# A graph network on one core: counting in a stage of its own with one-hots laid out edge-innermost, the projection moved into the sort

## The chip, the cores and the metric

One core of a Trainium2 chip runs the kernel. The metric is the device time of one execution in microseconds; the kernel before was run three times, and its profile is of one further execution. In the profile PE is TensorE's matmuls, PEld its weight loads, DVE is VectorE, ACT ScalarE, POOL GpSimd and SP SyncE; a "q" behind such a name is that engine's own instruction queue.

## What is computed

Two graph layers on 12500 nodes of 256 values and 200000 edges (`src`, `dst`, 18 edge attributes). Layer 0 is attention over the edges of each node, layer 1 a sheaf-like diffusion on 4 values a node; each is followed by a residual and a layer norm.

```
qkv = x @ Wqkv + bqkv                      # q: 128, k: 128, v: 256 columns
qe = q[src] * SCALE + edge_attr @ Wq_rpe + bq_rpe
ke = k[dst] + edge_attr @ Wk_rpe + bk_rpe
attn = segment_softmax(sum_d(qe * ke), src)
x = layernorm(x + segment_sum(v[dst] * attn, src))
s = x @ W_r + b_r;  diff = s[dst] - s[src]
flow = scatter_add(dst, diff) + scatter_add(src, -diff)
x = layernorm(x + gelu(flow @ W_o + b_o))
```

## The kernel before, in words

Nodes lie in 98 blocks of 128 (`NB`, `P`). Edges are read in 98 chunks (`NCH`) of 128 x 16 (`CT`). The stages run one behind the other, each in a block of its own, at whose end all engines meet: `constants`, `project_and_count`, `place_nodes`, `sort_edges`, `attend`, `finish_attention`, `diffuse`, `finish`. Each engine runs its own written-out program; semaphores order them.

`project_and_count` does two things that share nothing but the loop. Counting: for each chunk VectorE compares the 16 edges of every partition with a row of numbers and writes two one-hots, `hot_p` (L247: place in the block, 16 x 128) and `hot_b` (L249: which block, 16 x 98), two buffers each; 16 matmuls (L275) add their products up in `count_ps`, so that it holds the number of edges of each source node. Projection: for each block of nodes SyncE loads x (L204), TensorE transposes it (L264), ScalarE copies it out of PSUM (L292), TensorE multiplies with `w` and adds the bias by a matmul of three bf16 parts (L281, L282), ScalarE copies q and k, v out (L303, L304) and its queue stores them (L306, L308). Behind the last load of x, SyncE writes blank records over the whole table `rec_dram` (L214, 30 transfers of 868 KB). Ahead of the loop VectorE splits the bias into its parts and makes the index arrays from `src` (L232 to L239).

`place_nodes` turns the counts into the first place of every node (`base`). `sort_edges` then finds for each edge its place in the order by source, 8 tiles of 128 edges (a group, `G`) at a time, two groups a chunk: TensorE transposes one-hots and looks up places in a running table (L545, L547, L558, L561), ScalarE copies the table and the transposed one-hot out of PSUM (L577, L579), VectorE ranks edges within a tile (L506, L526), builds the one-hots of the next group (L458, L462) and the 8 records of the group before (L469 to L492, the last of them the row numbers), and GpSimd scatters the records to `rec_dram`, one indirect DMA a tile (L591). After three scatters of a group GpSimd waits for the landing of the group before and frees its slot (`slot_free`, L596), for which VectorE waits ahead of L469. SyncE loads the edge attributes (L434) two groups ahead.

`attend` gathers k, v (`kv_dram`) and q (`q_dram`) by the sorted records; nothing reads these two earlier.

Of the kernel before, what the change touches and what calls it, by code (L numbers as in the profile page):

```python
# [13 lines left out]
BF16 = mybir.dt.bfloat16  # L14
# [4 lines left out]
P = 128  # L19
# [4 lines left out]
NB = -(-N // P)  # L24
# [107 lines left out]
def project_and_count(nc, k, c, x, src, dst, Wqkv, bqkv, e, q_dram, kv_dram, rec_dram, counts):  # L132

    w = k.sb("w", [P, 2, DH * 2 + DIM])
# [4 lines left out]
    bias_rows = k.sb("bias_rows", [3, DH * 2 + DIM], BF16)  # L139
    ones_bf = k.sb("ones_bf", [3, P], BF16)  # L140
    xs = k.sb("x", [P, 2, DIM])
    xT = k.sb("xT", [P, 2, DIM])
    q = k.sb("q", [P, 2, DH])
    kv = k.sb("kv", [P, 2, DH + DIM])
# [5 lines left out]
    hot_p = k.sb("hot_p", [P, 2, CT, P], BF16)  # L150
    hot_b = k.sb("hot_b", [P, 2, CT, NB], BF16)
    xT_ps = [k.ps(f"xT_ps{h}", [P, DIM]) for h in range(2)]
    qkv_ps = [k.ps(f"qkv_ps{h}", [P, DH * 2 + DIM]) for h in range(2)]
    count_ps = k.ps("count_ps", [P, NB])
    padded = k.sem("padded")
    weights_in = k.sem("weights_in")
# [3 lines left out]
    x_in = [k.sem(f"x_in{h}") for h in range(2)]  # L160
    transposed = k.sem("transposed")
    xT_copied = k.sem("xT_copied")
    projected = k.sem("projected")
    q_copied = k.sem("q_copied")
    kv_copied = k.sem("kv_copied")
    rows_out = [k.sem(f"rows_out{h}") for h in range(2)]
# [7 lines left out]
    with nc.Block() as block:  # L174
# [11 lines left out]
        def _(sp):  # L186
            edges = [(e["src"], src), (e["dst"], dst)]
            sp.dma_start(e["src"][:, 0:FULL, :], src[0:FULL * P * CT].rearrange("(c p j) -> p c j", p=P, j=CT)).then_inc(edges_in, 16)
            sp.wait_ge(padded, 5)
# [7 lines left out]
            sp.wait_ge(bias_step, 5)  # L197
            for n in range(3):
                sp.dma_start(bias_rows[n:n + 1, :], bias_parts[:, n]).then_inc(bias_placed, 16)

            def load(b, h, i, rows=P):

                need(sp, transposed, 2 * i + h - 1)
                sp.dma_start(xs[0:rows, h, :], x[bass.ds(b * P, rows), :]).then_inc(x_in[h], 16)  # L204
            load(0, 0, 0)
            load(1, 1, 0)
            with sp.Fori(1, NB // 2 - 1) as i:
                for h in range(2):
                    load(2 * i + h, h, i)
            load(NB - 2, 0, NB // 2 - 1)  # L210
            load(NB - 1, 1, NB // 2 - 1, NLAST)

            for n in range(BLANKS):
                sp.dma_start(rec_dram[n * P * BLANK:(n + 1) * P * BLANK, :].rearrange("(p r) w -> p r w", p=P),  # L214
                             blank[:, :, :]).then_inc(blanks_out, 16)
# [4 lines left out]
        def _(dve):  # L220
            nc.vector.memset(ones_bf[:, :], 1.0).then_inc(bias_step, 1)
            dve.wait_ge(weights_in, 32)
# [9 lines left out]
            nc.vector.tensor_copy(e["src_f"][:, :], flat).then_inc(index_step, 1)  # L232
# [5 lines left out]
            nc.vector.tensor_copy(e["at"][:, :], scratch[:, :])  # L238
# [13 lines left out]

        @block.tensor
        def _(pe):
            pe.wait_ge(weights_in, 32)
            pe.wait_ge(bias_placed, 48)
            nc.tensor.matmul(count_ps[:, :], c["zeros_bf"][:, :], c["zeros_bf"][:, 0:NB], start=True, stop=False)

# [1428 lines left out]
```

## Time and profile before

| what | us |
|---|---|
| median of three runs | 8791.88 |
| lowest, highest run | 8785.62, 8796.49 |
| span of the profiled execution | 8792.4 |
| PE, PEld busy in it | 6915.6, 4874.7 |
| DVE, ACT, POOL busy | 6168.4, 4114.4, 4863.4 |

The span runs from the first to the last instruction of the profiled execution and is its time. Busy times are sums over stages that work differently: what a change to one stage does is read from that stage's own rows.

### The profile page before, as it was taken

What the parts mean: (1) busy time and instruction counts of PE and PEld (TensorE: products, weight loads), DVE (VectorE), ACT (ScalarE), POOL (GpSimd) and SP (SyncE); (2) the same over time, 40 slices, a digit from 0 to 9 for tenths busy, and PEclk for the clock granted to TensorE, in tenths of its full rate; (3) what the DMA queues carried; (4) which work ended last, traced back from release to release, by engine and by line L of the source; (5) the groups of instructions that cost most, each with busy time, mean ns of one, the idle gap of its engine ahead of it and who ended that gap; (6) DMA issues with size and microseconds to landing.
All of it is one profiled execution on the core that took longest, in us unless ns stands there. A gap on an engine that the chain in (4) does not pass through costs nothing. (4 is left out here: it accounts for less than half of the span.)

```text
span 8792.4 us, 190402 instructions
## 1 busy us (share of the span) xinstructions
PE 6915.6 (79%) x41774; PEld 4874.7 (55%) x41775; DVE 6168.4 (70%) x21936; ACT 4114.4 (47%) x11767; POOL 4863.4 (55%) x4940
## 2 busy tenths in 40 slices
PE   7767777777748888888888888888468888888885
PEld 3345555555536666666666666666444444444443
DVE  9867777777757777777777777777745555555557
ACT  2223333333324444444444444444157777777773
POOL 0057777777754444444444444444057777777772
PEclk9966565656559999999999999999578888888887
DMA  3420000000014444444444444446221111111112
GB/s 96 156 69 19 19 19 19 19 19 19 19 42 129 131 132 131 132 132 132 131 132 132 131 131 132 132 133 128 61 12 14 14 14 14 14 14 14 14 14 61
DMA packets 653061, 631.60 MB, mean 72 GB/s; under 512 B 186600, under 2 KB 568143, under 8 KB 653008
## 3 DMA queue, kind: packets, MB, share of 16 engines
q0 software_dynamic: 211328, 358.86, 16.7%
q1 hardware_dynamic: 413456, 246.43, 10.4%
q10 hardware_dynamic: 28224, 25.70, 0.8%
q8 instruction: 22, 0.36, 0.0%
q14 instruction: 31, 0.25, 0.0%
HBM read 540.28 MB, written 90.16 MB: 72 GB/s over the span
## 5 line engine op out<-in xcount | busy, mean ns | idle before, releaser
L798 POOL DMA_INDIRECT attend_kv<-kv_dram,attend_rec x1680 | 1619.0, 964 | 1974.6 <-PE attend_sum_ps L1026 1449.2
L1364 POOL DMA_INDIRECT diffuse_far<-stalks_dram,diffuse_rec x1680 | 1673.5, 996 | 803.8 <-issue 510.1
L591 POOL DMA_INDIRECT records_dram<-sort_rec,sort_row x1564 | 1567.4, 1002 | 523.6 <-issue 487.2
L1477 PE MATMUL diffuse_flow_ps<-diffuse_placed,diffuse_dst_hot 128*128 128x392 f32 x3360 | 1648.3, 607 | 220.9 <-DVE diffuse_placed L1440 218.7
L1026 PE MATMUL attend_sum_ps<-attend_kv,attend_hot 128*128 128x272 f32 x3360 | 1281.5, 500 | 288.4 <-DVE attend_kv L904 217.2
L547 PE MATMUL sort_other_ps<-all_ident,sort_src_f 128*128 128x128 f32 x1568 | 670.0, 427 | 585.0 <-DVE sort_junk_r L506 575.0
L577 ACT ACTIVATE sort_table<-sort_table_ps 128x98 f32<-128x98 f32 x1568 | 395.7, 252 | 1456.0 <-PE sort_table_ps L558 1396.5
L561 PE MATMUL sort_first_ps<-sort_table,sort_hot_pT 128*128 128x98 f32 x3136 | 1048.1, 434 | 0.0
L1026 PEld LDWEIGHTS attend_sum_ps<-attend_kv,attend_hot 128*128 128x128 f32 x3360 | 643.7, 225 | 729.2 <-DVE all_sums L911 413.0
L1440 DVE SCALAR_TENSOR_TENSOR diffuse_placed<-all_row,diffuse_of,diffuse_differs 128x392 f32<-128x392 f32 x1680 | 1007.8, 620 | 0.1
L911 DVE TENSOR_TENSOR all_sums<-all_sums,attend_sum_ps 128x272 f32 x1680 | 728.5, 434 | 345.4 <-PE attend_sum_ps L1026 206.5
L819 ACT ACTIVATE attend_hot<-all_row,attend_rec 128x128 f32<-128x128 f32 x1680 | 513.7, 388 | 836.6 <-PE attend_sum_ps L1026 836.6
L561 PEld LDWEIGHTS sort_first_ps<-sort_table,sort_hot_pT 128*128 128x128 f32 x3136 | 795.2, 311 | 84.9 <-ACT sort_hot_pT L579 0.3
L547 PEld LDWEIGHTS sort_other_ps<-all_ident,sort_src_f 128*128 128x128 f32 x1568 | 306.0, 195 | 761.7 <-DVE sort_junk_r L506 717.7
L1477 PEld LDWEIGHTS diffuse_flow_ps<-diffuse_placed,diffuse_dst_hot 128*128 128x128 f32 x3360 | 572.6, 214 | 246.3 <-DVE diffuse_placed L1440 225.1
L1018 PE MATMUL attend_qk_ps<-attend_q,attend_hotT 128*128 128x128 f32 x3360 | 591.3, 275 | 0.0
L506 DVE SCALAR_TENSOR_TENSOR sort_junk_r<-sort_other_ps,sort_src_f,sorting_after 128x128 bf16<-128x128 f32 x1568 | 540.5, 345 | 64.6 <-PE sort_other_ps L547 52.0
L904 DVE TENSOR_TENSOR attend_kv<-attend_kv 128x512 f32<-128x512 f32 x840 | 574.1, 683 | 0.0
L1018 PEld LDWEIGHTS attend_qk_ps<-attend_q,attend_hotT 128*128 128x128 f32 x3360 | 517.9, 194 | 45.3 <-issue 4.2
L1421 DVE TENSOR_TENSOR diffuse_differs<-diffuse_far,diffuse_near 128x32 f32<-128x32 f32 x210 | 42.4, 202 | 703.9 <-DMA diffuse_far<-stalks_dram,diffuse_rec 703.9
L1376 ACT ACTIVATE diffuse_hot<-all_row,diffuse_rec 128x128 bf16<-128x128 f32 x1680 | 510.7, 389 | 44.0 <-DMA diffuse_rec<-records_dram 44.0
L1486 PEld LDWEIGHTS diffuse_near_ps<-diffuse_stalk_parts,diffuse_hotT 128*128 128x128 bf16 x1680 | 191.7, 114 | 605.0 <-issue 555.5
(237 smaller groups left out, 14220.1 us busy)
## 6 DMA issues: line engine op xcount, KB each, us to landing
attend_q<-queries_dram SPq DMA_DIRECT2D x1680, 64.0 KB
attend_kv<-kv_dram,attend_rec POOLq DMA_INDIRECT x1680
diffuse_far<-stalks_dram,diffuse_rec POOLq DMA_INDIRECT x1680
records_dram<-project_blank SPq DMA_DIRECT2D x30, 868.0 KB, 22.0
attend_rec<-records_dram SPq DMA_DIRECT2D x210, 124.0 KB
diffuse_rec<-records_dram SPq DMA_DIRECT2D x210, 124.0 KB
records_dram<-sort_rec,sort_row POOLq DMA_INDIRECT x1564
kv_dram<-project_kv ACTq DMA_DIRECT2D x98, 192.0 KB, 2.2
```

Of the source, the lines that this page charges most:

```text
L506: nc.vector.scalar_tensor_tensor(junk_r[:, j], other_ps[j % 2][:, :], src_f[:, h, j:j + 1], c["after"][:, :], ALU.is_equal, ALU.mult, accu ...
L547: nc.tensor.transpose(other_ps[j % 2][:, :], src_f[:, h, j:j + 1].to_broadcast([P, P]), c["ident"][:, :]).then_inc(turned, 1)
L561: nc.tensor.matmul(first_ps[j % 2][:, :], hot_pT[:, j % 2], table[:, j % 2], start=True, stop=True).then_inc(looked_up, 1)
L591: nc.gpsimd.indirect_dma_start(rec_dram[:, :], bass.IndirectOffsetOnAxis(ap=row[0:parts, h, j:j + 1], axis=0), rec[0:parts, h, j], None).t ...
L798: nc.gpsimd.indirect_dma_start(kv[:, turn.slot, t, 0:DH + DIM], None, kv_dram[:, :], bass.IndirectOffsetOnAxis(ap=rec[:, turn.slot, t, DST ...
L904: nc.vector.tensor_tensor(values, values, pair[:, :, DH + DIM:].unsqueeze(3).to_broadcast([P, 2, H, DV]), ALU.mult).then_inc(weighted, 1)
L911: nc.vector.tensor_tensor(into, into, sum_ps[t % 2][:, 0:SUM], ALU.add).then_inc(tile_added, 1)
L1018: last = nc.tensor.matmul(qk_ps[u % 2][:, w, 0:DH], hotT[:, turn.slot, t], q[:, t], start=False, stop=True)
L1026: nc.tensor.matmul(sum_ps[t % 2][:, 0:SUM], hot[:, past.slot, t], kv[:, past.slot, t, DH:], start=True, stop=True).then_inc(tile_summed, 1)
L1364: nc.gpsimd.indirect_dma_start(far[:, turn.slot, t], None, stalks_dram[:, :], bass.IndirectOffsetOnAxis(ap=rec[:, turn.slot, t, DST:DST + ...
L1440: nc.vector.scalar_tensor_tensor(placed[:, t], spread(c["row"][:, 0:NB], STALK), of[:, turn.slot, t:t + 1], over(differs[:, turn.slot, t], ...
L1477: nc.tensor.matmul(flow_ps[:, :, :], dst_hot[:, turn.slot, t], placed[:, t], start=False, stop=False).then_inc(tile_into, 1)
```

## The change

The stage is renamed `count_edges` and keeps the counting alone. Its one-hots are laid out with the edge as the innermost axis, compared with a wide constant `row_wide`, in which each number stands 16 times in a row; the counting matmuls read them with a step of 16 elements. Three index copies go from VectorE to ScalarE. SyncE issues the blank records ahead of the weights. The weights `w`, `bias_rows` and `ones_bf` live on into the sort. There, chunk i also projects block i of the nodes, in five pieces on TensorE (`project_at`: after which tile of which group), in two halves of 256 columns through one PSUM tile, with single buffers for x, its transpose, q and k, v; ScalarE copies at three places and issues the two stores. SyncE loads a block of x ahead of each chunk's attributes. The diff, cut to its core:

```diff
-def project_and_count(nc, k, c, x, src, dst, Wqkv, bqkv, e, q_dram, kv_dram, rec_dram, counts):
+def count_edges(nc, k, c, src, dst, Wqkv, bqkv, e, proj, rec_dram, counts):
...
-    hot_p = k.sb("hot_p", [P, 2, CT, P], BF16)
-    hot_b = k.sb("hot_b", [P, 2, CT, NB], BF16)
+    row_wide = k.sb("row_wide", [P, P, CT], BF16)
+    hot_p = k.sb("hot_p", [P, 2, P, CT], BF16)
+    hot_b = k.sb("hot_b", [P, 2, NB, CT], BF16)
...
             sp.dma_start(e["src"][:, 0:FULL, :], src[0:FULL * P * CT].rearrange("(c p j) -> p c j", p=P, j=CT)).then_inc(edges_in, 16)
+            sp.dma_start(bias[:, :], bqkv.rearrange("(a n) -> a n", a=1)).then_inc(bias_in, 16)
             sp.wait_ge(padded, 5)
             for to, of in edges:
                 sp.dma_start(to[0:LAST_P, NCH - 1, 0:LAST_T],
                              of[FULL * P * CT:E].rearrange("(p j) -> p j", j=LAST_T)).then_inc(edges_in, 16)
-            sp.dma_start(w[:, :, :], Wqkv.rearrange("(a p) n -> p a n", p=P)).then_inc(weights_in, 16)
-            sp.dma_start(bias[:, :], bqkv.rearrange("(a n) -> a n", a=1)).then_inc(weights_in, 16)
             sp.dma_start(e["dst"][:, 0:FULL, :], dst[0:FULL * P * CT].rearrange("(c p j) -> p c j", p=P, j=CT)).then_inc(edges_in, 16)
-            ... (bias rows, the loads of x)
             for n in range(BLANKS):
                 sp.dma_start(rec_dram[n * P * BLANK:(n + 1) * P * BLANK, :].rearrange("(p r) w -> p r w", p=P),
                              blank[:, :, :]).then_inc(blanks_out, 16)
+            sp.dma_start(proj["w"][:, :, :], Wqkv.rearrange("(a p) n -> p a n", p=P)).then_inc(weights_in, 16)
+            sp.wait_ge(bias_step, 5)
+            for n in range(3):
+                sp.dma_start(proj["bias_rows"][n:n + 1, :], bias_parts[:, n]).then_inc(bias_placed, 16)
...
+            nc.vector.tensor_copy(row_wide[:, :, :], spread(c["row_bf"][:, :], CT)).then_inc(index_step, 1)
+            dve.wait_ge(bias_in, 16)
...
-                    nc.vector.tensor_tensor(hot_p[:, h], over(c["row_bf"][:, :], CT),
-                                            spread(at_bf[:, bass.ds(g * CT, CT)], P), ALU.is_equal).then_inc(hot_ready, 1)
-                    nc.vector.tensor_tensor(hot_b[:, h], over(c["row_bf"][:, 0:NB], CT),
-                                            spread(of_bf[:, bass.ds(g * CT, CT)], NB), ALU.is_equal).then_inc(hot_ready, 1)
+                    nc.vector.tensor_tensor(hot_p[:, h], row_wide[:, :, :], over(at_bf[:, bass.ds(g * CT, CT)], P),
+                                            ALU.is_equal).then_inc(hot_ready, 1)
+                    nc.vector.tensor_tensor(hot_b[:, h], row_wide[:, 0:NB, :], over(of_bf[:, bass.ds(g * CT, CT)], NB),
+                                            ALU.is_equal).then_inc(hot_ready, 1)
...
                     for j in range(CT):
-                        last = nc.tensor.matmul(count_ps[:, :], hot_p[:, h, j], hot_b[:, h, j], start=False, stop=False)
+                        last = nc.tensor.matmul(count_ps[:, :], hot_p[:, h, :, j], hot_b[:, h, :, j], start=False, stop=False)
...
+            act.wait_ge(edges_in, 64)
+            nc.scalar.activation(e["src_f"][:, :], flat, ACT.Copy)
+            act.wait_ge(index_step, 3)
+            nc.scalar.activation(e["at"][:, :], scratch[:, :], ACT.Copy)
+            nc.scalar.activation(e["of"][:, :], scratch2[:, :], ACT.Copy)
...
 def sort_edges(...)
+            def load_nodes(b, rows=P):
+                need(sp, x_turned, b)
+                sp.dma_start(xs[0:rows, :], x[bass.ds(b * P, rows), :]).then_inc(x_in, 16)
...
             with sp.Fori(1, FULL) as i:
+                load_nodes(i)
                 load(i, i)
...
+            def project(b, n):
+                if n == 0:
+                    pe.wait_ge(x_in, 16 * b + 16)
+                    need(pe, half_copied, 2 * b)
+                    for a in range(2):
+                        last = nc.tensor.transpose(node_ps[:, 0, a * P:(a + 1) * P], xs[:, a * P:(a + 1) * P], c["ident"][:, :])
+                    last.then_inc(x_turned, 1)
+                    return
+                half, a = divmod(n - 1, 2)
+                cols = slice(half * DIM, (half + 1) * DIM)
+                if n == 1:
+                    pe.wait_ge(x_copied, b + 1)
+                if n == 3:
+                    pe.wait_ge(q_copied, b + 1)
+                    pe.wait_ge(half_copied, 2 * b + 1)
+                nc.tensor.matmul(node_ps[:, 1], xT[:, a * P:(a + 1) * P], proj["w"][:, a, cols], start=(a == 0), stop=False)
+                if a == 1:
+                    nc.tensor.matmul(node_ps[:, 1], proj["ones_bf"][:, :], proj["bias_rows"][:, cols], start=False, stop=True).then_inc(projected, 1)
+            project_at = {(0, 1): 0, (0, 5): 1, (0, 7): 2, (1, 3): 3, (1, 5): 4}
...
+                        if (h, j) in project_at:
+                            project(i, project_at[h, j])
...
+                        if (h, j) == (0, 3):
+                            act.wait_ge(x_turned, i + 1)
+                            need(act, projected, 2 * i)
+                            nc.scalar.activation(xT[:, :], node_ps[:, 0], ACT.Copy).then_inc(x_copied, 1)
+                        elif (h, j) == (1, 1):
+                            act.wait_ge(projected, 2 * i + 1)
+                            need(act, rows_out, 32 * i)
+                            nc.scalar.activation(q[:, :], node_ps[:, 1, 0:DH], ACT.Copy, scale=SCALE).then_inc(q_copied, 1)
+                            nc.scalar.activation(kv[:, 0:DH], node_ps[:, 1, DH:], ACT.Copy).then_inc(half_copied, 1)
+                            act.wait_ge(q_copied, i + 1)
+                            act.dma_start(q_dram[bass.ds(i, 1), :, :].rearrange("a p d -> p (a d)"), q[:, :]).then_inc(rows_out, 16)
+                        elif (h, j) == (1, 7):
+                            act.wait_ge(projected, 2 * i + 2)
+                            nc.scalar.activation(kv[:, DH:], node_ps[:, 1], ACT.Copy).then_inc(half_copied, 1)
+                            act.wait_ge(half_copied, 2 * i + 2)
+                            act.dma_start(kv_dram[bass.ds(i * P, P), :], kv[:, :]).then_inc(rows_out, 16)
             rounds(act, NCH, body)
+            act.wait_ge(rows_out, 32 * NB)
```

## Rows read from the trace of the kernel before

**Rows 1.** Stretches: length, then busy time (instructions) by engine, clock, DMA share, GB/s.

```profile
core 0: us, PE busy (x) PEld busy (x) DVE busy (x) ACT busy (x) POOL busy (x), PEclk, DMA share, GB/s
29.00:411.00 382.00, 327.73 (x2229) 162.81 (x2229) 382.00 (x196) 100.00 (x288) 0.00 (x0) 1.00 0.33 107
411.00:470.00 59.00, 3.16 (x23) 1.61 (x23) 0.38 (x1) 1.57 (x5) 0.04 (x1) 0.57 0.98 401
...
479.00:499.00 20.00, 14.97 (x93) 11.02 (x94) 17.98 (x108) 7.68 (x36) 0.37 (x1) 0.76 0.04 10
499.00:2561.00 2062.00, 1457.92 (x7751) 1181.40 (x7750) 1482.61 (x9892) 651.76 (x3100) 1566.91 (x1564) 0.62 0.09 19
```

**Rows 2.** Groups of instructions, 0 to 415 us: busy, mean ns | idle before, releaser.

```profile
L247 DVE TENSOR_TENSOR project_hot_p<-sorting_row_bf,project_at_bf 128x2048 bf16<-128x2048 bf16 x98 | 224.3, 2288 | 0.0
L281 PE MATMUL project_qkv_ps<-project_w,project_xT 128*128 128x512 f32 x392 | 192.0, 613 | 0.0
L249 DVE TENSOR_TENSOR project_hot_b<-sorting_row_bf,project_of_bf 128x1568 bf16<-128x1568 bf16 x98 | 175.3, 1789 | 0.0
L275 PE MATMUL project_count_ps<-project_hot_b,project_hot_p 128*128 128x98 bf16 x1568 | 88.4, 208 | 58.3 <-DVE project_hot_b L249 58.3
...
L264 PE MATMUL project_xT_ps<-all_ident,project_x 128*128 128x128 f32 x196 | 43.2, 303 | 0.9 <-DMA project_x<-in_x_dram 0.9
L282 PE MATMUL project_qkv_ps<-project_bias_rows,project_ones_bf 3*128 3x512 bf16 x98 | 37.7, 385 | 0.0
L292 ACT ACTIVATE project_xT<-project_xT_ps 128x256 f32<-128x256 f32 x98 | 37.6, 383 | 113.6 <-issue 52.4 <-ACT project_kv L304 40.2 <-PE project_xT_ps L264 20.9
...
L237 DVE CAST project_of_bf<-project_scratch 128x1568 bf16<-128x1568 int32 x1 | 1.0, 970 | 0.0
```

**Rows 3.** Timeline, start of the program: start us, duration us, instruction [idle before].

```profile
12.19 0.39 SPq L195 DMA_DIRECT2D sorting_dst<-in_dst_dram  x1
...
22.36 0.98 DVE L232 CAST sorting_src_f<-sorting_src 128x1568 f32<-128x1568 int32 x1 [4.78 <-DMA sorting_dst<-in_dst_dram]
...
28.69 2.29 DVE L247 TENSOR_TENSOR project_hot_p<-sorting_row_bf,project_at_bf 128x2048 bf16<-128x2048 bf16 x1
```

**Rows 4.** Timeline, end of the first stage.

```profile
400.02 48.10 SPq L214 DMA_DIRECT2D records_dram<-project_blank  x29
...
409.59 1.79 DVE L249 TENSOR_TENSOR project_hot_b<-sorting_row_bf,project_of_bf 128x1568 bf16<-128x1568 bf16 x1
...
420.24 0.25 ACT L311 ACTIVATE sorting_counts<-project_count_ps 128x98 f32<-128x98 f32 x1 [1.34 <-issue]
...
469.99 0.72 PE L344 MATMUL place_within<-sorting_counts,sorting_before 128*128 128x98 f32 x2 [55.40 <-PEq L174]
```

**Rows 5.** Timeline inside the counting loop, one chunk's burst and one DMA issue.

```profile
200.26 0.38 ACTq L306 DMA_DIRECT2D queries_dram<-project_q  x1
...
204.52 0.90 PE L275 MATMUL project_count_ps<-project_hot_b,project_hot_p 128*128 128x98 bf16 x16 [0.54 <-DVE project_hot_b L249]
```

**Rows 6.** Waits of GpSimd, 490 to 2570 us: us in total, times, longest.

```profile
POOL records_dram L591 <- issue: 487.2, 1537, 1.8
POOL records_dram L591 <- DVE sort_row L492: 28.5, 1, 28.5
POOL records_dram L591 <- DMA records_dram<-sort_rec,sort_row: 7.9, 26, 0.3
```

**Rows 7.** Waits of VectorE, 480 to 2545 us.

```profile
DVE sort_place_i L469 <- POOLq L596: 485.4, 193, 4.3
```

**Rows 8.** Timeline inside the sort, around one hand-over from VectorE to GpSimd.

```profile
1505.46 0.15 DVE L492 TENSOR_TENSOR sort_row<-sort_row_hi,sort_row_pt 128x8 int32<-128x8 int32 x1
...
1509.43 0.95 POOL L591 DMA_INDIRECT records_dram<-sort_rec,sort_row  x1 [0.31 <-issue]
1510.68 1.21 POOL L591 DMA_INDIRECT records_dram<-sort_rec,sort_row  x1 [0.30 <-issue]
```

**Rows 9.** Instructions on one PSUM tile of attend: duration ns min/median/max.

```profile
L1061 PE MATMUL attend_node_ps<-attend_lastsT,attend_hot x3360: 179/263/395, 2631.7 to 6174.3; 128*128 128x17 f32 x198
L1073 PE MATMUL attend_node_ps<-attend_maxima_row,attend_hotT x3360: 190/263/376, 2637.6 to 6179.9; 128*128 128x16 f32 x198
```

More of the change, by code:

```diff
@@ L138, in project_and_count @@
     bias_parts = k.sb("bias_parts", [1, 3, DH * 2 + DIM], BF16)
[L139 to L144, printed above, removed]
     blank = k.sb("blank", [P, BLANK, REC])
@@ L149, in project_and_count @@
     of_bf = k.sb("of_bf", [P, NCH * CT], BF16)
-    hot_p = k.sb("hot_p", [P, 2, CT, P], BF16)
-    hot_b = k.sb("hot_b", [P, 2, CT, NB], BF16)
-    xT_ps = [k.ps(f"xT_ps{h}", [P, DIM]) for h in range(2)]
-    qkv_ps = [k.ps(f"qkv_ps{h}", [P, DH * 2 + DIM]) for h in range(2)]
+    row_wide = k.sb("row_wide", [P, P, CT], BF16)
+    hot_p = k.sb("hot_p", [P, 2, P, CT], BF16)
+    hot_b = k.sb("hot_b", [P, 2, NB, CT], BF16)
     count_ps = k.ps("count_ps", [P, NB])
     padded = k.sem("padded")
+    bias_in = k.sem("bias_in")
     weights_in = k.sem("weights_in")
@@ L159, in project_and_count @@
     edges_in = k.sem("edges_in")
[L160 to L166, printed above, removed]
     blanks_out = k.sem("blanks_out")
@@ L254, in _, with body @@
         def _(pe):
-            pe.wait_ge(weights_in, 32)
-            pe.wait_ge(bias_placed, 48)
             nc.tensor.matmul(count_ps[:, :], c["zeros_bf"][:, :], c["zeros_bf"][:, 0:NB], start=True, stop=False)
-            def turn(g, h, i):
-                pe.wait_ge(x_in[h], 16 * i + 16)
-                need(pe, xT_copied, g - 1)
-                for a in range(2):
-                    last = nc.tensor.transpose(xT_ps[h][:, a * P:(a + 1) * P], xs[:, h, a * P:(a + 1) * P], c["ident"][:, :])
-                last.then_inc(transposed, 1)
-            turn(0, 0, 0)
-            def body(i, last_round):
+            def body(i):
                 for h in range(2):
-                    g = 2 * i + h
-                    if not (last_round and h == 1):
-                        turn(g + 1, 1 - h, i + h)
-                    pe.wait_ge(hot_ready, 2 * g + 2)
+                    pe.wait_ge(hot_ready, 2 * (2 * i + h) + 2)
                     for j in range(CT):
-                        last = nc.tensor.matmul(count_ps[:, :], hot_p[:, h, j], hot_b[:, h, j], start=False, stop=False)
+                        last = nc.tensor.matmul(count_ps[:, :], hot_p[:, h, :, j], hot_b[:, h, :, j], start=False, stop=False)
                     last.then_inc(counted, 1)
-                    pe.wait_ge(xT_copied, g + 1)
-                    need(pe, kv_copied, g - 1)
-                    for a in range(2):
-                        nc.tensor.matmul(qkv_ps[h][:, :], xT[:, h, a * P:(a + 1) * P], w[:, a], start=(a == 0), stop=False)
-                    nc.tensor.matmul(qkv_ps[h][:, :], ones_bf[:, :], bias_rows[:, :], start=False, stop=True).then_inc(projected, 1)
-            rounds_ahead(pe, NB // 2, body)
+            rounds(pe, NCH // 2, body)
             nc.tensor.matmul(count_ps[:, :], c["zeros_bf"][:, :], c["zeros_bf"][:, 0:NB], start=False, stop=True).then_inc(all_counted, 1)
@@ L406, in sort_edges @@
     table_ps = k.ps("table_ps", [P, NB])
+    xs = k.sb("x", [P, DIM])
+    xT = k.sb("xT", [P, DIM])
+    q = k.sb("q", [P, DH])
+    kv = k.sb("kv", [P, DH + DIM])
+    node_ps = k.ps("node_ps", [P, 2, DIM])
+    x_in = k.sem("x_in")
+    x_turned = k.sem("x_turned")
+    x_copied = k.sem("x_copied")
+    projected = k.sem("projected")
+    q_copied = k.sem("q_copied")
+    half_copied = k.sem("half_copied")
+    rows_out = k.sem("rows_out")
     one_set = k.sem("one_set")
@@ L1640, in graph_network @@
             with ExitStack() as stage:
-                project_and_count(nc, Room(nc, stage, "project"), c, x, src, dst, Wqkv, bqkv, e, q_dram, kv_dram, rec_dram, counts)
+                count_edges(nc, Room(nc, stage, "count"), c, src, dst, Wqkv, bqkv, e, proj, rec_dram, counts)
             with ExitStack() as stage:
@@ L1644, in graph_network @@
             with ExitStack() as stage:
-                sort_edges(nc, Room(nc, stage, "sort"), c, e, edge_attr, base, rec_dram)
+                sort_edges(nc, Room(nc, stage, "sort"), c, e, edge_attr, base, rec_dram, x, proj, q_dram, kv_dram)
         packed = k.sb("packed", [1, ST // 4], I32)
```

50 lines of the change are left out of this document (9 added, 41 removed).

## The prediction

> **What bounds the kernel now.** First come the stretches of time, with each engine's busy time and the granted TensorE clock [rows 1]. The program runs its stages one behind the other, and the change touches the first 2561 us: a stage that projects and counts (29 to 411), a stretch in which almost nothing computes while the DMA engines are 98% busy (411 to 470), the start of the sort (479 to 499) and the sort (499 to 2561). The reader is to see that the bound differs: VectorE is busy for all 382 us of the first, DMA fills the second, and in the sort VectorE, TensorE and GpSimd are each at about 71 to 76%, so busy shares alone do not name its bound.
>
> The groups of instructions of the first stage [rows 2] show what VectorE's 382 us are: 98 one-hots of 2048 elements at 2288 ns and 98 of 1568 at 1789 ns. From the first one-hot's start at 28.69 [rows 3] to the last one's end at 409.59 + 1.79 = 411.38 [rows 4] is 382.7 us, 3.905 us a chunk. (The two durations add up to 4.08: neighbours overlap a little.) The timeline of the loop [rows 5] shows TensorE's 16 counting matmuls of a chunk as one burst of 0.90 us: it waits for the one-hots and never holds them up.
>
> The tail [rows 4]: SyncE issues the 30 writes that blank the record table only from 400 us on, behind the last load of x. They move 26 MB at about 400 GB/s [rows 1], and the next stage's first matmul starts at 469.99, 58.6 us after VectorE's last one-hot. The counts were ready at 420.5.
>
> For the sort I read the waits of GpSimd [rows 6]: 487.2 us ended by nothing that the profile shows, 7.9 us by a DMA. With the 1566.9 us busy [rows 1] that is 2062.0 of 2062 us: GpSimd is never kept waiting once started, and 1564 scatters in 2062 us, 1.318 us each or 10.55 us a group of 8, set the sort's pace. The waits of VectorE say the same from the other side [rows 7]: it stood 485.4 us, 193 times, for GpSimd to free a slot, 2.515 us a group. That is the room that the sort's other engines have. The timeline gives a second reserve [rows 8]: the rows of the next group are ready at 1505.61, and GpSimd comes to that group at 1509.43, 3.8 us later.
>
> **The change, part by part.**
>
> *One-hots.* The same elements are compared, but both inputs and the output now have 16-bit elements next to each other, where before one input stood still along the innermost axis. Between the two forms of [rows 2] one element costs (2288 - 1789)/480 = 1.04 ns. No row has a two-input 16-bit operation without a standing operand, so its price is bounded: from above by the rows as they are (no gain), from below by the one-input casts [rows 2], 1568 elements in 970 ns, which is just what 1789 ns becomes if half the elements' time goes (1789 - 784 x 1.04 = 974). I take half, since the cast shows VectorE passing two elements in that time. Saved per chunk: (1024 + 784) x 1.04 = 1.88 us; 98 chunks: 184 us. The loop becomes 2.02 us a chunk, 198 us in all. The Trainium skill (VectorE: DVE Perf Modes, "The perf-mode tier table") gives two-input operations on 16-bit SBUF data twice the single rate, 1224 ns for 2048 elements; by that figure the sum would be the same within 3 us.
>
> *TensorE's reads.* The 16 matmuls of a chunk now take weights and moving columns with a step of 32 bytes. Contiguous, the burst [rows 5] costs (0.90 - 0.208)/15 = 46 ns each. TensorE keeps up as long as one costs less than 2.02/16 = 126 ns. The nearest strided rows are far off: fp32 matmuls of 16 columns 36 bytes apart against 17 contiguous columns [rows 9]: median 263 ns both, minimum 190 against 179. So below: no cost (46 ns); above: 11 ns over 16 columns, 0.7 ns a column, 98 columns: 46 + 67 = 113 ns, still under 126. I take hidden. At the lower clock level, which the sort has for most of its time (mean 0.62, [rows 1]), 46 doubles to 92, and with the 67 it is 159 ns: then TensorE sets the pace (rival A).
>
> The Trainium skill (Advanced Engine Details and Errata, "Memory Cachelines") speaks against this layout: accesses that go to another 16-byte line each time pay a penalty. Here every element would. It gives no figure, and [rows 9] show next to none; it is rival A.
>
> *Start.* Three of seven index casts and shifts leave VectorE for ScalarE, 0.9 us each between starts (22.36 to 28.69 for seven, [rows 3]), 2.7 us; the load of dst goes out ahead of the weights, which I put at 0.5 us. Saved 3 us (1 to 5). The bias arithmetic and the new wide row constant fall into VectorE's wait for the edges (over at 22.36, [rows 3]); without that cover they would cost about 4 us. ScalarE's three copies hide behind the 198 us of counting.
>
> *Blanks.* They are now issued right behind dst at about 12 us, and at 401 GB/s [rows 1] need some 65 us, hidden behind 198 us of counting; the weights and the three bias rows queue behind them on SyncE and are needed only by the sort. If that cover were gone, the 59 us would come back. After VectorE's last one-hot remain a burst of 0.90, the closing matmul, the copy of the counts and the hand-over: 2.5 us for 58.6. Saved 56 us.
>
> *Projection in the sort.* Per chunk (two groups) TensorE gets, from [rows 2] divided by 98 and at full clock: 192.0/98 = 1.96 us of matmuls (same columns, in halves), 0.385 of bias, 0.44 of transposes: 2.79 us. At the sort's mean clock 2.79/0.62 = 4.5, at half clock throughout 5.6. The room is 2 x 2.515 = 5.03 us. ScalarE gets four copies of at most 0.383 and two DMA issues of 0.38 [rows 2, 5]: 2.3 us, and what is queued behind them is the table copy that TensorE's next tile waits for; ScalarE is busy only 652 of 2062 us [rows 1], so most of it lies in its own gaps. In the first stage, busier, TensorE had clock 1.00, in the sort 0.62 [rows 1]; a sort with more matmuls should not have less. I take it as hidden: cost 0 in steady state. The 98 loads of x go through SyncE ahead of each pair of edge loads, waiting for the transposes of the block before, which are done a whole group earlier. GpSimd's queue gets nothing. The stores of q and kv (256 KB a chunk) share the DMA engines with the scatters, at a 9% share; GpSimd asks for the previous group's landing after three scatters, and that wait was last in 26 cases, never beyond 0.3 us [rows 6]. Cost 0 to 20 us, taken as 0.
>
> What is not hidden is the first chunk: GpSimd's first scatter waits for group 0 once, for VectorE's row numbers [rows 6], and all five pieces of projection come before its rows are ready. Between 0 and 6 us; taken 3.
>
> *Sum.* The profiled span is 8792.4 us, 0.5 above the median of the runs, so it needs no correction. 8792.4 - 184 - 3 - 56 + 3 = **8552 us**.
>
> **The rivals.**
>
> *A: TensorE sets the pace of counting.* With reads at 159 ns, a chunk takes 2.55 us instead of 2.02: 98 x 0.53 = 52 us back, 8604. For it: the projection's matmuls leave the stage, and in the sort TensorE had the lower level for most of the time [rows 1]. Against: [rows 9].
>
> *B: the sort becomes bound by the TensorE and ScalarE chain.* If 4.5 us on TensorE and half of ScalarE's 2.3 all lie on the path, 5.65 - 5.03 = 0.6 us a chunk: 61 us, 8613; with GpSimd's waits for the stores' traffic, the same place and order of size. Against: much of the additions overlaps VectorE's own 8 us a group.
>
> *C: the one-hots gain nothing* (the comparison keeps its 1.04 ns an element). 8552 + 184 = 8736. For it: no row shows the gain for two inputs.
>
> *D, the other side: the projection is wholly additive in the sort at half clock.* 5.6 + 2.3 = 7.9 a chunk, 2.87 above the room: 281 us, 8833, slower. It decides from 240/98 = 2.45 us a chunk above the room, that is from 7.5 us of added chain.
>
> **How the numbers follow.** The likeliest case is the sum, with 64%, and a range of its own of 8530 to 8580: the start, the first chunk, and 195 groups of GpSimd at 0.1 us either way, because its scatters lengthen to 1.2 us in places [rows 8] by what runs beside them. A gets 14%, B 12%, C 5%, D 5%. The range for 8 in 10 reaches over A and B, whose costs are the least known: 8525 to 8645. Beyond lie C, D and the far end of A. A change of 0.2% (18 us) is about the least that a measurement of this kernel tells from none: faster 94%, within 1%, slower 5%.
>
> **What would show it.** Right: one-hots of about 1.22 and 0.97 us; VectorE without gaps from about 25 to 223 us; the next stage's first matmul near 226; blanks landed before 100 us; GpSimd's scatters still 1.32 us apart with no wait for VectorE after the first, and VectorE's wait for slots shrunk from 2.5 us a group but still there. Wrong: gaps on VectorE in counting that end with the counting matmuls (A); GpSimd waiting for rows or landings (B, D); one-hots at 2.29 us (C).

## The result, and the profile after

The changed kernel takes 8663.94 us (median of four runs, 8656.33 to 8680.47) against 8794.18 us for the kernel before on the same chip (four runs, 8785.62 to 8801.78): ratio 0.9854, 95% interval 0.9841 to 0.9866. It is faster, as forecast, but by 130 us instead of 240, and 19 us above the range. The profiled execution has a span of 8654.6 us; it is the fastest of the four.

Groups of instructions of the changed kernel, 0 to 350 us (busy us, mean ns of one | idle before, releaser); the answers to [rows 2]:

```profile
L234 PE MATMUL count_count_ps<-count_hot_b,count_hot_p 128*128 128x98 bf16 x1568 | 289.0, 365 | 23.1 <-DVE count_hot_b L222 23.1
L234 PEld LDWEIGHTS count_count_ps<-count_hot_b,count_hot_p 128*128 128x128 bf16 x1568 | 229.8, 147 | 82.0 <-DVE count_hot_b L222 23.2
L220 DVE TENSOR_TENSOR count_hot_p<-count_row_wide,count_at_bf 128x2048 bf16<-128x2048 bf16 x98 | 120.1, 1226 | 80.8 <-PE count_count_ps L234 80.8
L222 DVE TENSOR_TENSOR count_hot_b<-count_row_wide,count_of_bf 128x1568 bf16<-128x1568 bf16 x98 | 94.8, 967 | 0.0
```

The one-hots take 1226 and 967 ns, as worked out. But the arrow between the engines has turned round: before, TensorE waited for VectorE; now VectorE stands 80.8 us waiting for the counting matmuls, and TensorE, after its start, for nothing. Its busy time has gone from 88.4 us [rows 2] to 289.0. The timeline of a chunk and the end of the loop (start us, duration us), the answers to [rows 5] and [rows 4]:

```profile
149.77 4.79 PE L234 MATMUL count_count_ps<-count_hot_b,count_hot_p 128*128 128x98 bf16 x25
...
150.28 1.22 DVE L220 TENSOR_TENSOR count_hot_p<-count_row_wide,count_at_bf 128x2048 bf16<-128x2048 bf16 x1 [0.85 <-PE count_count_ps L234]
151.42 0.97 DVE L222 TENSOR_TENSOR count_hot_b<-count_row_wide,count_of_bf 128x1568 bf16<-128x1568 bf16 x1
153.22 1.23 DVE L220 TENSOR_TENSOR count_hot_p<-count_row_wide,count_at_bf 128x2048 bf16<-128x2048 bf16 x1 [0.83 <-PE count_count_ps L234]
...
315.26 0.25 ACT L248 ACTIVATE sorting_counts<-count_count_ps 128x98 f32<-128x98 f32 x1 [290.24 <-PE count_count_ps L237]
...
315.98 0.72 PE L279 MATMUL place_within<-sorting_counts,sorting_before 128*128 128x98 f32 x2 [0.76 <-PEq L160]
```

A chunk now takes 2.94 us (150.28 to 153.22): 16 matmuls of 184 ns. The counts are out at 315.5 and the next stage starts 0.5 us later: the 58.6 us tail of [rows 4] is gone. The stretches (columns as in [rows 1]; 345.9 and 2414.5 are the first and the last scatter's starts):

```profile
100.00:200.00 100.00, 100.00 (x545) 79.61 (x543) 71.75 (x68) 0.00 (x0) 0.00 (x0) 1.00 0.00 0
...
345.90:2414.50 2068.60, 1571.26 (x8919) 1142.21 (x8919) 1526.00 (x9895) 738.51 (x3490) 1573.39 (x1563) 0.81 0.15 37
```

100/545 = 183.5 ns a matmul. The granted clock is recorded as 1.00, the higher of TensorE's two levels, but the matmuls themselves say otherwise. The sort's transposes of bf16 one-hots, all of one shape, follow soon behind the counting:

```profile
333.86 0.31 PE L502 MATMUL sort_hot_pT_ps<-sorting_ident_bf,sort_hot_p 128*128 128x128 bf16 x1
...
335.72 0.22 PE L502 MATMUL sort_hot_pT_ps<-sorting_ident_bf,sort_hot_p 128*128 128x128 bf16 x1
```

They take 0.29 to 0.31 us up to 333.9 us and 0.22 from 335.7 on, while 1.00 is recorded before and after that step; in the version in fours (below) the same transposes take 0.29 to 0.31 us at a recorded 0.50 (234 to 240 us) and 0.22 at 1.00 (245 to 250 us). So when the counting ended, TensorE was most likely at the lower level, and since neither its weight loads (142 to 153 ns) nor its matmuls change between 30 and 300 us, most likely all through the loop. GpSimd's waits in the sort, the answers to [rows 6], and VectorE's for a slot, the answer to [rows 7]:

```profile
POOL records_dram L588 <- issue: 462.3, 1455, 1.8
POOL records_dram L588 <- DVE sort_row L449: 49.7, 66, 29.8
POOL records_dram L588 <- DMA records_dram<-sort_rec,sort_row: 13.1, 43, 0.3
```

```profile
DVE sort_place_i L426 <- POOLq L593: 265.1, 182, 7.0
```

Against the prediction's own sum, the profiled span divides so:

| stretch | predicted us | measured us | difference |
|---|---|---|---|
| start to the next stage's first matmul | 470 - 184 - 3 - 56 = 227 | 316.0 | +89.0 |
| from there to the first scatter | 28.6 + 3 | 29.9 | -1.7 |
| first to last scatter | 2061.6 | 2068.6 | +7.0 |
| last scatter to the end | 6232.2 | 6240.1 | +7.9 |

Together 102.2 of the 102.6 by which the span exceeds 8552 (the rest is rounding). The last row is no effect that can be read: in the thirteen profiled kernels of this study that stretch is 6217 to 6253 us, in no order with the edits. The question is the first row.

### The profile page after: what moved, and what is told of

It reads as the page before. It is cut to its first block and busy times, and to the rows that moved or that the text cites. A ratio compares the mean times of both kernels' runs of the same rounds, so it can differ in the third digit from the quotient of the medians.

```text
span 8654.6 us, 191422 instructions
## 1 busy us (share of the span) xinstructions
PE 7002.4 (81%) x42264; PEld 4912.7 (57%) x42265; DVE 6036.1 (70%) x21934; ACT 4103.8 (47%) x11868; POOL 4868.7 (56%) x4940
## 5 line engine op out<-in xcount | busy, mean ns | idle before, releaser
L588 POOL DMA_INDIRECT records_dram<-sort_rec,sort_row x1564 | 1574.3, 1007 | 525.1 <-issue 462.3
L504 PE MATMUL sort_other_ps<-all_ident,sort_src_f 128*128 128x128 f32 x1568 | 547.0, 349 | 386.1 <-DVE sort_junk_r L463 374.3
L539 PE MATMUL sort_first_ps<-sort_table,sort_hot_pT 128*128 128x98 f32 x3136 | 844.5, 359 | 1.9
L539 PEld LDWEIGHTS sort_first_ps<-sort_table,sort_hot_pT 128*128 128x128 f32 x3136 | 603.1, 239 | 111.8 <-issue 23.0
L504 PEld LDWEIGHTS sort_other_ps<-all_ident,sort_src_f 128*128 128x128 f32 x1568 | 261.2, 167 | 512.0 <-DVE sort_junk_r L463 489.5
L483 DVE SCALAR_TENSOR_TENSOR sort_junk_v<-sort_first_ps,sort_hot_b 128x98 bf16<-128x98 f32 x1568 | 395.1, 252 | 199.5 <-PE sort_first_ps L539 187.4
```

Source lines behind the costliest of these rows:

```text
L504: nc.tensor.transpose(other_ps[j % 2][:, :], src_f[:, h, j:j + 1].to_broadcast([P, P]), c["ident"][:, :]).then_inc(turned, 1)
L539: nc.tensor.matmul(first_ps[j % 2][:, :], hot_pT[:, j % 2], table[:, j % 2], start=True, stop=True).then_inc(looked_up, 1)
L588: nc.gpsimd.indirect_dma_start(rec_dram[:, :], bass.IndirectOffsetOnAxis(ap=row[0:parts, h, j:j + 1], axis=0), rec[0:parts, h, j], None).t ...
```

## The experiments

### Which step, and whose read

**Pairs and eights.** The changed kernel with the one-hots laid out in groups of W edges, `[CT // W, P, W]`, so that the matmuls read with a step of 2W bytes: 4 and 16 instead of 32. VectorE compares as many elements, still with neighbours innermost.

```diff
-    hot_p = k.sb("hot_p", [P, 2, P, CT], BF16)
+    hot_p = k.sb("hot_p", [P, 2, CT // W, P, W], BF16)        # hot_b alike
-    last = nc.tensor.matmul(count_ps[:, :], hot_p[:, h, :, j], hot_b[:, h, :, j], ...)
+    last = nc.tensor.matmul(count_ps[:, :], hot_p[:, h, j // W, :, j % W], hot_b[:, h, j // W, :, j % W], ...)
```

W = 2: 

> Edges laid out in pairs innermost (16-bit elements two by two), so TensorE reads with a step of 4 bytes instead of 32; VectorE still has 16-bit neighbours on both inputs. Theory 1 (the price of a counting matmul comes from reads that leave a short memory line each time): 46 to 60 ns a matmul instead of 184, VectorE sets the pace again at 2.02 us a chunk, the counting loop takes 198 to 205 us instead of 289, the kernel about 8575. Rival (any step other than 1 costs the same, for example because a faster way of loading weights is lost): still 184 ns, 289 us, 8664. Rival (VectorE at its doubled rate and TensorE disturb each other): one-hots still at 1.2 and 0.97 us and still 184 ns.

W = 8: 

> Eight edges innermost: a step of 16 bytes. Theory 1: each element is in another 16-byte line, so the full price, 184 ns a matmul, loop 289 us, 8664. If the price grows with the distance instead: between 46 and 184 ns, loop between 198 and 289.

Pairs: 8559.93 us (four runs; ratio to the kernel before 0.9736, interval 0.972 to 0.9752), 104 us under the changed kernel. Eights: 8643.79 (one run). The groups of each, pairs first, then eights:

```profile
L239 PE MATMUL count_count_ps<-count_hot_b,count_hot_p 128*128 128x98 bf16 x1568 | 136.0, 267 | 83.8 <-DVE count_hot_b L228 83.8
L227 DVE TENSOR_TENSOR count_hot_p<-count_row_wide,count_at_bf 128x2048 bf16<-128x2048 bf16 x98 | 119.1, 1215 | 0.0
```

```profile
L239 PE MATMUL count_count_ps<-count_hot_b,count_hot_p 128*128 128x98 bf16 x1568 | 284.0, 361 | 22.6 <-DVE count_hot_b L228 22.6
L227 DVE TENSOR_TENSOR count_hot_p<-count_row_wide,count_at_bf 128x2048 bf16<-128x2048 bf16 x98 | 120.1, 1225 | 76.0 <-PE count_count_ps L239 75.9
```

With pairs VectorE has no gap, a chunk takes 2.02 us and the next stage starts at 223.7 us, 3 us ahead of the prediction's 227. With eights nearly nothing is gained, 284.0/1568 = 181 ns a matmul. So the whole shortfall of the loop is the step of TensorE's reads, and it is not VectorE's writing beside it, which is the same in all three. Nor is it the clock: most bursts of pairs took 1.49 us, (1.49 - 0.28)/15 = 81 ns a matmul, which is the lower level (from 80 to 100 us it is also the recorded one, 0.50), and these still fit under VectorE's 2.02. The closing matmul of the loop, on contiguous zeros, shows the level at the end of each; pairs (recorded 1.00), fours (recorded 0.50, below) and the changed kernel (recorded 1.00):

```profile
L242 PE MATMUL count_count_ps<-sorting_zeros_bf x1: 206/206/206, 222.8 to 222.8; 128*128 128x98 bf16 x1
...
L242 PE MATMUL count_count_ps<-sorting_zeros_bf x1: 262/262/262, 223.2 to 223.2; 128*128 128x98 bf16 x1
...
L237 PE MATMUL count_count_ps<-sorting_zeros_bf x1: 263/263/263, 315.0 to 315.0; 128*128 128x98 bf16 x1
```

It took 261 ns in eights, too.

**Weights or moving columns.** One of the two one-hots goes back to its old layout, contiguous for TensorE: `hot_b` in the first, so that the weights (`hot_p`) alone have the 32-byte step, `hot_p` in the second, so that the moving columns alone have it.

```diff
-    nc.tensor.matmul(count_ps[:, :], hot_p[:, h, :, j], hot_b[:, h, :, j], ...)
+    nc.tensor.matmul(count_ps[:, :], hot_p[:, h, :, j], hot_b[:, h, j], ...)      # weights strided
+    nc.tensor.matmul(count_ps[:, :], hot_p[:, h, j], hot_b[:, h, :, j], ...)      # moving strided
```

> hot_p as in the change (weights read with a step of 32 bytes), hot_b as before the change (moving columns contiguous, one-hot back at 1.79 us). VectorE then needs 2.84 us a chunk. If the price is that of the weight loads: about 180 ns a matmul, a burst of 2.9 us, loop 289 us. If it is that of the moving columns: 46 to 60 ns, a burst of 0.9 us, VectorE without gaps, loop 280 us. If both share it: in between.

> hot_b as in the change (moving columns read with a step of 32 bytes), hot_p as before the change (weights contiguous, one-hot back at 2.29 us). VectorE then needs 3.08 us a chunk and sets the pace in every case, loop 302 us. If the price is that of the moving columns: a burst of 2.9 us; if that of the weight loads: 0.9 us; if both share it: in between.

They took 8630.25 and 8671.18 us (one run each). One burst of each, from the timelines, weights first:

```profile
151.61 1.53 PE L234 MATMUL count_count_ps<-count_hot_b,count_hot_p 128*128 128x98 bf16 x16 [1.31 <-DVE count_hot_b L222]
```

```profile
154.92 3.02 PE L234 MATMUL count_count_ps<-count_hot_b,count_hot_p 128*128 128x98 bf16 x16 [0.18 <-DVE count_hot_b L222]
```

Less the first matmul's own duration (mean 285 and 357 ns), (1.53 - 0.285)/15 = 83 ns with strided weights, (3.02 - 0.357)/15 = 178 ns with strided moving columns, against 184 with both. The recorded clock was 1.00 from 100 to 200 us in both, but the closing matmuls took 285 and 262 ns, as at the lower level. There the columns of the version in pairs cost 81 ns, so the 83 with strided weights are what the level alone makes, and the moving columns carry the price. Whether strided weights cost something at the higher level, where 46 ns is the price with neither, no run shows. In the second kernel VectorE writes `hot_p` in the old, slow way and the 178 ns stay, which speaks again against VectorE as the cause. With both strided the matmul costs 6 ns more than with strided columns alone. The second kernel's loop took 3.20 us a chunk, set by VectorE (busy for 99 of the 100 us from 100 to 200), and not the 3.08 that were expected.

**Fours, and every matmul twice.** What lies between 4 and 16 bytes tells a price that needs a second element out of what is fetched (8 bytes free) from one in proportion to what is fetched. Fours are the edit above with W = 4:

> As the changed kernel, but the one-hots are laid out in fours of edges, so TensorE reads its columns with a step of 8 bytes. The theory that the price belongs to a step at which a column gets hardly anything else out of what is fetched with it (free at 4 bytes, full at 16): at 8 bytes it is free or nearly so, 46 ns a matmul at full clock or 82 at half clock, VectorE has no gaps at 2.02 us a chunk, the next stage's first matmul comes at 222 to 230 us, and the time is 8555 to 8580. The rival, that the price grows steadily with the step up to a ceiling: about 120 to 150 ns a matmul, 1.9 to 2.4 us a chunk on TensorE, the next stage at 223 to 265 us and 8560 to 8615.

8560.45 us (four runs; 0.9735, 0.9719 to 0.9752): the time is that of pairs, VectorE without gaps, next stage at 224.2. But all 97 whole bursts took 1.62 to 1.65 us, about 90 ns a matmul, in stretches with a recorded clock of 1.00 (30 to 40 us) and of 0.50 (50 to 100 us) alike. That is neither theory's number at full clock, and since 1.00 is recorded in places where the lower level held, it could be the lower level's. So every matmul was done twice, into a second PSUM tile, to press TensorE:

```diff
+    nc.tensor.matmul(again_ps[:, :], hot_p[:, h, j // W, :, j % W], hot_b[:, h, j // W, :, j % W], ...)
     last = nc.tensor.matmul(count_ps[:, :], hot_p[:, h, j // W, :, j % W], hot_b[:, h, j // W, :, j % W], ...)
```

> One-hots in pairs (a step of 4 bytes), and every counting matmul is done twice, the second into a PSUM tile that nobody reads: 32 matmuls a chunk, so TensorE is pressed and the time of one can be read at full clock. Both theories agree here: 46 ns each, a burst of 32 in about 1.7 us, under VectorE's 2.02, so VectorE has no gaps and the next stage's first matmul comes at 223 to 226 us, 8555 to 8580 us. If the columns cost more than the contiguous ones even at 4 bytes, the burst goes beyond 2.02 and VectorE waits.

> One-hots in fours (a step of 8 bytes), every counting matmul done twice in the same way. The theory that each 16-byte line fetched for the moving columns costs about 1.84 ns (98 columns at 8 bytes take 49 lines, 90 ns, which the single burst of 1.63 us fits at recorded clocks of 1.00 and 0.50 alike): 32 matmuls take 2.95 us a chunk, VectorE waits for TensorE, the next stage's first matmul comes at 305 to 320 us and the time is 8645 to 8670. The rival, that a step of 8 bytes is free and the 1.63 us was a lower clock: 46 ns each, 1.7 us, no waits, 223 to 230 us and 8555 to 8580.

8577.63 and 8650.36 us (one run each). The stretch from 100 to 200 us, pairs twice first:

```profile
100.00:200.00 100.00, 81.56 (x1582) 74.13 (x1579) 100.00 (x100) 0.00 (x0) 0.00 (x0) 1.00 0.00 0
```

```profile
100.00:200.00 100.00, 100.00 (x1092) 100.00 (x1090) 71.89 (x69) 0.00 (x0) 0.00 (x0) 1.00 0.00 0
```

Pairs take 81.56 us for 1582/32 chunks, 1.65 us a chunk, (1.65 - 0.21)/31 = 46 ns a matmul, the contiguous price of the higher level: free. Fours take 100/1092 = 91.6 ns, TensorE has no gap, and the next stage starts at 315.0. The level rises in this run at about 31 us, as its weight loads show (from 25 to 30 us, then from 36 to 50; in fours, at a recorded 0.50, their median is 126 ns):

```profile
L242 PEld LDWEIGHTS count_count_ps<-count_hot_b,count_hot_p x22: 123/127/133, 26.1 to 29.9; 128*128 128x128 bf16 x22
...
L242 PEld LDWEIGHTS count_count_ps<-count_hot_b,count_hot_p x77: 115/117/120, 36.0 to 49.9; 128*128 128x128 bf16 x77
```

The matmuls stay some 91 ns apart before and after, so the price of 8 bytes does not depend on the level. A matmul of 98 columns thus takes 46 ns at a step of 4 bytes (81 at the lower level), 92 at 8 bytes at either level, and 181 and 184 at 16 and 32 bytes, for which no run shows the higher level. From 4 to 16 bytes that is in proportion to the step, and flat from there. The Trainium skill (Advanced Engine Details and Errata, "Memory Cachelines") gives SBUF lines of 16 bytes, and a penalty where each access goes to another line: 98 columns at 8 bytes lie on 49 lines, 91.6/49 = 1.87 ns each, at 32 bytes on 98, 184/98 = 1.88. The runs agree with the line. The page also says that at least two hits on a line are needed to absorb the latency; here two columns a line do not absorb it, only four do.

### The blanks

**Late again.** The changed kernel, with the blanks held back until 95 chunks are counted:

```diff
+            sp.wait_ge(counted, 95)
             for n in range(BLANKS):
                 sp.dma_start(rec_dram...)
```

> As the changed kernel, but the blank records are written only when 95 chunks are counted, so they lie behind the counting loop again. The theory that moving them ahead was worth its 56 us: the next stage's first matmul comes at 370 to 376 us instead of 316, and the time is 8715 to 8730. The rival, that the blanks cost nothing at either place (the next stage needs none of them and the sort could begin meanwhile): 316 and 8655 to 8675.

8723.32 us (one run), 59 above the changed kernel, as the first theory has it. The next stage's first matmuls, from the view of its line:

```profile
L280 PE MATMUL place_within<-sorting_counts,sorting_before x2: 423/462/502, 374.6 to 374.9; 128*128 128x98 f32 x2
```

**Early in the kernel before.** The same move alone, without the new stage: the 30 writes ahead of the bias rows and the loads of x.

```diff
+            for n in range(BLANKS):
+                sp.dma_start(rec_dram...)
             sp.wait_ge(bias_step, 5)
             ... (bias rows, the loads of x)
-            for n in range(BLANKS):
-                sp.dma_start(rec_dram...)
```

> The kernel before, with only the writing of the blank records moved ahead of the loads of x. If the 56 us that the blanks gave were to be had without the counting's own stage, the time falls to about 8738. The theory that they need the new stage: in the old one the x loads stand behind some 60 us of blanks, and the projection of the first block stands ahead of the counting on TensorE and the evictions, so the loop starts later by about what the tail gives back, and the time is 8780 to 8800. In between means that part of the blanks is hidden behind the loop's own slack.

8800.74 us against 8797.69, ratio 1.000 (0.999 to 1.001): nothing gained. Its timeline at the start of the loop shows what is late instead:

```profile
65.65 5.67 SPq L202 DMA_DIRECT2D project_bias_rows<-project_bias_parts  x3
...
87.35 0.24 PE L257 MATMUL project_count_ps<-sorting_zeros_bf 128*128 128x98 bf16 x1 [87.35 <-DMA project_bias_rows<-project_bias_parts]
...
90.03 2.29 DVE L247 TENSOR_TENSOR project_hot_p<-sorting_row_bf,project_at_bf 128x2048 bf16<-128x2048 bf16 x1 [53.79 <-PE project_count_ps L275]
```

The bias rows go out behind the blanks, TensorE's program begins with a wait for them, and VectorE stands 53.8 us after two chunks with no buffer free; the next stage starts at 471.4. So the 56 us are a gift of the new stage: its counting needs nothing from SyncE's queue but the edges, and so the blanks can go first.

### The projection's price in the sort

Twice the projection is left out of the sort, once from the changed kernel and once from the version in pairs; filler rows are written to `q_dram` and `kv_dram` behind the blanks, under the counting loop.

```diff
-                        if (h, j) in project_at:
-                            project(i, project_at[h, j])
...                       (and ScalarE's three pieces, SyncE's load_nodes)
+            sp.dma_start(q_dram[a:a + n, :, :].rearrange("b p d -> p b d"), flat_blank[...])   # count_edges; kv_dram alike
```

> This kernel leaves the projection out of the sort: no loads of x rows, no turns, no matmuls and no evictions for it; finite filler rows for queries, keys and values are written while the counting loop runs, so the output is not the reference's. The theory that the projection cost the sort little (about 3 us in the first chunk and 0 to 10 over the rest): the first scatter follows the start of the sort by 19.7 us as before the change, the stretch from the first to the last scatter is 2060 to 2072 us, GpSimd waits for VectorE's row numbers once instead of 66 times, VectorE's wait for a freed slot is back at about 2.4 us a group instead of 1.45, and the time is 8640 to 8665 us, 0 to 20 below the changed kernel. The rival, that the projection took a large share of the shortfall (half a chunk's slack, and 40 us or more of the sort), makes the stretch 2030 us or less and the time 8625 or less.

> One-hots in pairs, and the projection left out of the sort with filler rows written in its place, so the output is not the reference's: a second measurement of what the projection costs in the sort, against the version in pairs. If the 27 us between the medians of the changed kernel and its version without the projection are its price: about 8533. If the price is the 12 us by which the scatters' stretch is longer with it (2070 against 2058 in the mean): about 8548. If it is variation alone: about 8560.

Without the projection: 8637.13 us (four runs; ratio 0.9818, 0.9802 to 0.9835), 27 below the changed kernel; in pairs 8539.41 (five runs; 0.9708, 0.9695 to 0.9721), 20.5 below pairs. That is more than the 0 to 20 of the first theory and less than the 40 of its rival (by the ratios to the kernel before on the same chip the differences are 32 and 25 us). From the first to the last scatter it is 2051.5 and 2050.3 us, which lies between the 2060 to 2072 of the first theory and the 2030 of the rival; in the nine profiled kernels with the projection in the sort 2061.6 to 2081.3, mean 2071.2. Against the same program without the projection the price is thus some 20 us by the stretches and 20 to 32 by the times. The sort of pairs without projection, its stretch from first to last scatter, and GpSimd's waits ahead of the scatters:

```profile
254.40:2304.70 2050.30, 1458.78 (x7753) 1184.60 (x7752) 1489.62 (x9894) 651.56 (x3100) 1555.24 (x1563) 0.61 0.09 19
```

```profile
  issue: 485.6, 1532
  DVE sort_row L465: 30.2, 2
  DMA records_dram<-sort_rec,sort_row: 9.2, 30
```

Its waits add up to 525.0 us; those of the changed kernel, above, to 462.3 + 49.7 + 13.1 = 525.1. What differs is GpSimd's busy time, 1555.2 against 1573.4: 18.2 of the 18.3 us between the two stretches. The 1563 scatters take 12 ns longer each, while the DMA engines move 37 GB/s instead of 19. But the projection need not be what lengthens them. The stretch of the kernel with strided weights (projection in the sort), and that of the kernel before (none):

```profile
334.20:2395.80 2061.60, 1575.30 (x8919) 1152.53 (x8919) 1525.19 (x9896) 738.50 (x3490) 1566.43 (x1564) 0.80 0.15 37
...
498.60:2560.20 2061.60, 1458.32 (x7752) 1181.74 (x7752) 1483.01 (x9895) 651.76 (x3100) 1566.48 (x1564) 0.62 0.09 19
```

Both take 2061.6 us, with the same busy time of GpSimd. In all thirteen profiled kernels the stretch less GpSimd's busy time is 494.7 to 495.2 us, so all that differs between their sorts is the duration of the scatters: 1555 to 1567 us in the four without the projection in the sort, 1566 to 1586 in the nine with it. What sets it, the projection, its traffic or something else that differs between the kernels, was not tried; nor why the sort without projection is 11 us shorter here than in the kernel before (2061.6, and 2062.3 with the blanks early), whose sort has the same instructions. Against that kernel the nine are longer by 9 us in the mean, the changed kernel itself by 7.

## Why the prediction was wrong, point by point

- **One-hots: right in their own time, not in what they give.** 1.22 and 0.97 us were forecast and measured; the Trainium skill's figure of 1224 ns (VectorE: DVE Perf Modes, "The perf-mode tier table") meets the 1226. Shown by pairs to give the whole forecast loop once TensorE keeps up.
- **TensorE's reads: the step that failed.** "above: 11 ns over 16 columns, 0.7 ns a column, ... 113 ns, still under 126" was no upper bound: it is 1.9 ns a column, against 0.47 (46 ns) at the contiguous price of the higher level and 0.83 (81 ns) at that of the lower; 184 ns in all, and 16 of them are 2.94 us against VectorE's 2.02. 98 x 0.92 = 90 us, practically all of the difference. The nearest rows [rows 9] are unlikely to have shown it. Their bursts, from the timeline of the kernel before:

```profile
4005.19 1.98 PEld L1061 LDWEIGHTS attend_node_ps<-attend_lastsT,attend_hot 128*128 128x128 f32 x16
4005.41 1.85 PE L1061 MATMUL attend_node_ps<-attend_lastsT,attend_hot 128*128 128x17 f32 x16
...
4009.80 1.86 PEld L1073 LDWEIGHTS attend_node_ps<-attend_maxima_row,attend_hotT 128*128 128x128 f32 x16 [0.38 <-DVE attend_maxima_row L991]
4009.81 1.96 PE L1073 MATMUL attend_node_ps<-attend_maxima_row,attend_hotT 128*128 128x16 f32 x16 [0.19 <-DVE attend_maxima_row L991]
```

  The weight loads fill both bursts, 1.98 and 1.86 us for 16, 111 to 119 ns apart (their own median duration is 192); 16 strided columns at the bf16 kernel's 1.88 ns would be 30 ns, an estimate, and would vanish below that. I compared the durations of single matmuls, which hold much that overlaps with the next one (208 ns at a spacing of 46 in [rows 2, 5]), in a place where another thing set the spacing.
- **Rival A: the right mechanism, the wrong price.** TensorE did set the pace. I gave it 159 ns, 92 for the lower clock and 67 for the step; it was 184, hence 8604 instead of the 8642 that 98 x 0.92 on top of 8552 would make. The lower level was most likely there, as the rival has it, but the sum was not: the lower level alone costs 81 ns, and what a step costs does not come on top of that (92 ns at 8 bytes at either level). And the clock alone was no danger: in pairs it was 0.57 from 100 to 200 us, most bursts took 1.49 us, and VectorE's 2.02 covered them. The rule of the Trainium skill on lines (Advanced Engine Details and Errata, "Memory Cachelines"), which I set aside for [rows 9], was the better guide.
- **Start: right.** The first one-hot begins at 24.01 us; 25 was forecast.
- **Blanks: right.** 56 us forecast, 59 by the run with them late; and the cover that I named is needed, as the kernel before with early blanks shows.
- **Projection in the sort: the sum nearly right, the reason not.** Nothing was forecast in steady state and 3 us for the first chunk. The first chunk cost 1.3 (28.6 to 29.9 us from the next stage's first matmul to the first scatter). The rest costs some 20 us or somewhat more against the same program without it, at or above the upper end of my 0 to 20, and 9 in the mean (7 in the changed kernel) against the kernel before. VectorE's slack fell from 2.5 to 265.1/182 = 1.46 us a group, so rival B's chain did move. Its sign appeared too, 66 waits of GpSimd for VectorE's row numbers (49.7 us) where there had been one (28.5), but it did not come to bind: all of GpSimd's waits together are 525.1 us against 523.6 before. The difference sits in the scatters' own durations, which I had charged only as a spread, "by what runs beside them"; that cause is not shown.
- **Rivals C and D fell:** the one-hots gained all that was forecast, and the projection added 20 to 32 us, not 281.

## What to carry to other kernels

A layout that is good for the engine that writes is paid for by the engine that reads: before choosing which axis is innermost, price the reader's step, and take the smallest group of neighbours that serves both (two 16-bit elements here: full gain for VectorE, no cost for TensorE). A bound from another place in the trace holds only if the thing in question set the pace there; look at the spacing of a burst and at the weight loads beside it, not at one instruction's duration. And a load of bookkeeping writes can go under a loop only if nothing that the loop waits for stands behind them in the queue.

## What the runs showed of the hardware that was not expected

- TensorE's price for strided bf16 moving columns: 46 ns for 98 columns at 4 bytes at the higher level (81 at the lower), 92 at 8 bytes at either level, 181 at 16 and 184 at 32 with the lower level most likely. Strided weights (128 columns at 32 bytes) cost no more than the lower level itself, 83 ns a matmul against 81, and next to nothing beside strided moving columns (178 to 184).
- The price of 8 bytes does not follow the clock: in fours done twice the matmuls are some 91 ns apart before and after the rise at about 31 us.
- The granted clock that is recorded for a stretch is not always that of the matmuls in it. In the changed kernel it is 1.00 while the transposes go from 0.31 to 0.22 us. In pairs this stretch has 1.00, with 7.44/5 = 1.49 us a burst, the 81 ns a matmul of the lower level; bursts of 0.91 to 0.99 us come later, the first at 54 us:

```profile
30.00:40.00 10.00, 7.44 (x80) 6.38 (x80) 10.00 (x11) 0.00 (x0) 0.00 (x0) 1.00 1.01 414
```

- The mean duration of GpSimd's scatters differs from kernel to kernel, from 995 to 1015 ns, with no wait to show for it, and the whole difference between the sorts is made of it; its cause is open.
